# A selective-scan kernel on eight cores: dt_proj copied out of PSUM at once, one Silu stretch a slot, the softplus maximum within it

**Profile.** How to read it: one execution, slowest core, us unless ns; L and a number is a source line. 1 busy time by engine, 2 the same in 40 slices (tenths; PEclk the granted TensorE clock), 3 DMA queues, 4 the chain that set the end, 5 groups by cost and what they waited for, 6 DMA issues and landing times.

```text
span 3444.9 us, 37789 instructions; the slowest of 8 cores (3422.8 to 3444.9 us)
## 1 busy us (share of the span) xinstructions
PE 2510.5 (73%) x10048; PEld 978.9 (28%) x10048; DVE 2653.8 (77%) x1521; ACT 2199.7 (64%) x2873; POOL 2393.2 (69%) x760
## 2 busy tenths in 40 slices
PE   5985667766766777777767777777577765569999
PEld 2442222222222223222222223222122221124444
DVE  4238888888889887888889988999999999951111
ACT  5556888788757777777667777777556565531211
POOL 9307778777877776777778877888898898832122
PEclk9997888888877778777778888888777776669999
DMA  5863222222142212122332222222311120024443
GB/s 189 244 205 124 86 92 86 86 85 78 47 131 59 68 56 72 48 64 81 102 131 86 86 92 89 86 86 77 107 37 40 48 78 25 19 98 150 166 155 125
DMA packets 179078, 325.94 MB, mean 95 GB/s; under 512 B 79535, under 2 KB 96303, under 8 KB 173624
## 3 DMA queue, kind: packets, MB, share of 16 engines
q1 hardware_dynamic: 178872, 323.53, 29.8%
HBM read 226.87 MB, written 96.61 MB: 94 GB/s over the span
## 4 chain that ended last, share of the span: by engine, by line
PE 34%; DVE 29%; issue 17%; ACT 13%; POOL 3%; DMA 2%; DVEq 1%; ACTq 0%; SPq 0%; POOLq 0%
DVE hb L712 26%; PE psf L1044 11%; PE psf L1237 7%; ACT psf L897 4%; PE psf L1062 4%; PE psf L1107 4%; PE psf L1223 3%; PE psf L1098 3%; POOL pbf L1293 3%; ACT L897 2%; DVE yb L691 1%; ACT lnf L769 1%; ACT uc L828 1%; ACT L828 1%; ACT L818 1%
## 5 line engine op out<-in xcount | busy, mean ns | idle before, releaser
L1293 POOL TENSOR_TENSOR pbf<-wu,brep 128x2048 bf16<-128x2048 bf16 x512 | 2078.6, 4062 | 547.1 <-DVE hb L712 529.5
L712 DVE TENSOR_TENSOR_SCAN hb<-psf,hst,pbf 128x1024 bf16<-128x1024 f32 x768 | 1752.7, 2333 | 188.6 <-ACT psf L897 136.3
L897 ACT ACTIVATE psf<-dl,aneg 128x1024 f32<-128x1024 f32 x1024 | 1137.1, 1115 | 551.1 <-DVE hb L712 546.2
L1107 PE MATMUL psf<-hb,idb 128*128 128x512 bf16 x2048 | 730.8, 465 | 640.3 <-DVE hb L712 637.8
L712 DVE TENSOR_TENSOR_SCAN hb<-psf,pbf 128x1024 bf16<-128x1024 f32 x256 | 572.1, 2274 | 86.5 <-ACT psf L897 70.4
L1044 PE MATMUL psf<-xh,win 128*128 128x512 bf16 x2048 | 569.0, 437 | 22.2 <-ACT lnf L769 10.9
L1098 PE MATMUL psf<-uc,wdt 128*128 128x512 bf16 x2048 | 495.3, 398 | 12.4 <-ACT bsb L837 12.4
L1107 PEld LDWEIGHTS psf<-hb,idb 128*128 128x128 bf16 x2048 | 183.2, 105 | 1083.9 <-issue 1008.0
L1044 PEld LDWEIGHTS psf<-xh,win 128*128 128x128 bf16 x2048 | 224.0, 111 | 367.3 <-issue 218.3
L738 DVE TENSOR_TENSOR uc<-psf,uc 128x512 f32<-128x512 f32 x64 | 44.3, 692 | 337.1 <-PE psf L1241 337.1
L1304 POOL TENSOR_TENSOR uc<-uc 128x1024 f32<-128x1024 f32 x32 | 75.2, 2350 | 320.6 <-DVE uc L738 320.6
(11 more groups left out here) (79 smaller groups left out, 1855.7 us busy)
## 6 DMA issues: line engine op xcount, KB each, us to landing
win<-win_sp SPq DMA_DIRECT2D x48, 512.0 KB, 5.3
wdt<-wdt_sp SPq DMA_DIRECT2D x48, 512.0 KB, 4.8
wst<-wz_t SPq DMA_DIRECT2D x40, 512.0 KB, 4.6
sz_sp<-szo SPq DMA_DIRECT2D x128, 128.0 KB, 3.7
brep<-b_sp SPq DMA_DIRECT2D x16, 1024.0 KB, 10.5
szr<-sz_sp SPq DMA_DIRECT2D x64, 256.0 KB, 3.9
yb_sp<-yb SPq DMA_DIRECT2D x64, 256.0 KB, 3.2
brep<-yb_sp SPq DMA_DIRECT2D x32, 512.0 KB, 4.9
```

Source lines behind the costliest of these rows:

```text
L712: h.tensor_tensor_scan(hb[:, m % 8, :], dab[m % 2], pbf[:, m // 2 % 3, s % 2, :], 0.0 if c == 0 else hst[:, j, s:s + 1], ALU.mult, ALU.add ...
L897: h.activation(dab[m % 2], dl[:, q % 2, :], AF.Exp, scale=aneg[:, q % NJ, s:s + 1]).then_inc(a_da, 1)
L1107: x = h.matmul(yps[:, p * HT:(p + 1) * HT], idb[:], hb[:, m % 8, p * HT:(p + 1) * HT], start=False, stop=(s == S - 1))
L1293: h.tensor_tensor(pbf[:, m // 2 % 3], wu[:, q % 2, None, :].broadcast_to([128, 2, TS]), brep[:, 2 * k:2 * k + 2, :], ALU.mult).then_inc(g_ ...
```

**Starting point.**

| quantity | value |
|---|---|
| two times, us | 3431.64, 3577.44 |
| the profiled execution, us | 3446.43 |
| its span on the slowest core, us | 3444.9 |
| spans of the eight cores, us | 3422.8 to 3444.9 |
| PE busy | 2510.5 us, 73% |
| DVE busy | 2653.8 us, 77% |
| ScalarE (ACT) busy | 2199.7 us, 64% |
| GpSimd (POOL) busy | 2393.2 us, 69% |
| one GpSimd product (L1293), 512 in all | 4.06 us |
| one scan (L712), 1024 in all | 2.27 to 2.33 us |
| one decay (L897), 1024 in all | 1.12 us |

**Task.**

```python
xz = (layernorm(xn) * gamma + beta) @ in_proj_w      # 1024 -> 4096
u, z = split(xz)                                   # 2048 each
u = silu(causal_conv1d(u, conv_w, width 4) + conv_b)
B = (u @ x_proj_w)[..., 16:]
delta = softplus(u @ dt_proj_w + dt_proj_b)        # 2048 -> 2048
h = h * exp(delta * A) + (u * delta) * B           # a scan over time, 16 states
y = (sum over states of h + u * D) * silu(z)
s = y @ out_proj_w + xn
out = x + s * silu(tanh(xn @ W @ W1 @ W2 + bias))
```

**Patch.** dt_proj is copied from PSUM to `dl` with its bias by ScalarE (`dt_out`), soon after its products; softplus's three steps then work in SBUF on 1024 columns at once rather than on two halves, and DVE takes the maximum of the two SBUF tiles `dl` and `sp`. z is copied raw from PSUM to `zf` (`z_raw`), and its Silu (`z_silu`) is done in the next item's stretch, right behind that item's convolution (`v_out`). A class `Slot` holds the places of everything between the states, for PE, ScalarE and DVE. `nmr` of the layernorm moves from DVE to ScalarE, as two operations. `wdt` has one buffer instead of two, the layernorm tiles sit in other slots, and SyncE's DMAs are put into the new order.

```diff
-LNJ = (0, 1, 2, 3, 5, 8, 9, 11)
+LNJ = (0, 1, 3, 4, 9, 10, 12, 13)
...
+        self.p_d = 4 if last else 2 if spill else 1
+        self.a_d = self.p_d + 4
+        k = 1 if self.lt or last else 2
+        self.a_sp = tuple(self.a_d + k + i for i in range(3))
+        self.v_mx = 12 if last else 11 if spill else 10
+        self.p_t, self.a_xh, self.a_xn = 5, (9, 10), 11
+        k = 9 if self.lt else 8 if spill else 12 if two else 4
+        self.p_u, self.p_v = k, k + 2
+        self.a_u = 12 if self.lt else k + 3
+        self.a_v = 18 if two else 15 if self.lt else 14 if spill else 10
+        self.p_z = 16 if self.lt else 14 if spill else 10
+        self.a_z = 18 if self.lt else 17 if spill else 13
...
-            def delta(d, p):
-                h.wait_ge(a_ln, 2 * d + p + 1)
...
-                h.scalar_tensor_tensor(
-                    dl[:, d % 2, p * HT:(p + 1) * HT], bank(p, "d", d),
-                    prmv(P_DTB + d % NJ), sp[:, p, :], ALU.add,
-                    ALU.max).then_inc(b_sem(e_b, p, "d", d), 1)
+            def delta(d):
+                h.wait_ge(a_ln, d + 1)
+                h.tensor_tensor(dl[:, d % 2, :], dl[:, d % 2, :], sp[:],
+                                ALU.max).then_inc(v_dl, 1)
...
-                    if s == 6 and ln:
...
-                        h.tensor_scalar(nmr[:, n, :], rr[:, n, :],
-                                        st[:, n, 0:1], -1.0, ALU.mult,
-                                        ALU.mult).then_inc(v_mr, 1)
-                    if q + 1 < NQ and s in (9 + late, 10 + late):
-                        delta(q + 1, s - 9 - late)
+                    if q + 1 < NQ and s == sl.v_mx:
+                        delta(q + 1)
...
+            def z_raw(i, p):
+                filled(h, p, "z", i)
...
+                h.activation(zf[:, p, :], bank(p, "z", i),
+                             AF.Identity).then_inc(b_sem(e_b, p, "z", i), 1)
+            def z_silu(i):
...
+                h.activation(szo.rearrange("p a t -> p (a t)"),
+                             zf.rearrange("p a t -> p (a t)"),
+                             AF.Silu).then_inc(a_zs, 1)
...
+            def dt_out(d, p):
+                filled(h, p, "d", d)
...
+                h.activation(dl[:, d % 2, p * HT:(p + 1) * HT],
+                             bank(p, "d", d), AF.Identity,
+                             bias=prmv(P_DTB + d % NJ)).then_inc(
+                                 b_sem(e_b, p, "d", d), 1)
+            def sp_step(d, k):
...
+                    h.activation(sp[:], dl[:, d % 2, :], AF.Relu,
+                                 bias=cl(C_CL), scale=-1.0).then_inc(a_rl, 1)
...
+                    h.activation(sp[:], sp[:], AF.Exp, bias=cl(C_CL),
+                                 scale=-1.0).then_inc(a_ex, 1)
...
+                    h.activation(sp[:], sp[:], AF.Ln,
+                                 bias=cl(C_ONE)).then_inc(a_ln, 1)
...
                     if its and s == sl.a_v:
                         v_out(its[-1])
+                        if z_of(q) is not None:
+                            z_silu(z_of(q))
```

More of the change, by code:

```diff
@@ L37, in items, with __init__, z_of @@
     return [j + 1] if j < 15 else []
-def pending(q):
-    c, j = divmod(q - 1, NJ)
-    if q == 0 or c >= NCH - 1 or not items(j):
-        return None
-    return (c + 1) * NJ + items(j)[-1]
+class Slot:
+    def __init__(self, q):
+        c, j = divmod(q, NJ)
+        self.c, self.j, self.q = c, j, q
+        front = c < NCH - 1
+        self.its = [(c + 1) * NJ + i for i in items(j)] if front else []
+        self.ln = c < NCH - 2 and j in LNJ
+        self.lt = c < NCH - 2 and j in LNT
+        self.n = (c + 2) * TT + LNJ.index(j) if self.ln else None
+        self.nt = (c + 2) * TT + LNT.index(j) if self.lt else None
+        two = len(self.its) == 2
+        spill = front and j == 8
+        last = front and j == NJ - 1
+        self.p_d = 4 if last else 2 if spill else 1
[10 more added lines that the diff above has]
+        self.a_z = 18 if self.lt else 17 if spill else 13
+        self.two, self.spill, self.last = two, spill, last
+def z_of(q):
+    s = Slot(q)
+    if s.c == NCH - 1 or s.j == 0:
+        return None
+    if s.last:
+        return (s.c + 2) * NJ - 1
+    return s.its[0] - 1
 def bank_order():
@@ L70, in bank_order @@
             its = [(c + 1) * NJ + i for i in items(j)]
+            if j == 8:
+                yield "z", its[0] - 1
             for i in its:
@@ L73, in bank_order @@
                 yield "v", i
-                yield "z", i
+                if len(its) < 2 or i == its[0]:
+                    yield "z", i
         elif j in MJ:
@@ L408, in _ @@
                     h.dma_start(out=fb_sp, in_=fbr[1]).then_inc(d_fbs, 16)
[L409 to L421, removed]
             nst = 0
@@ L433, in stage, with store_wdt, store_wz @@
                 nst += 1
-            nxt = NJ + 1
+            stage(wdt_t[1][:, 0:D])
+            load_cd(NJ)
+            store_sz(NJ - 1)
+            h.wait_ge(v_cw, NJ + 1)
+            h.dma_start(out=wdt_sp[0], in_=wdt.rearrange(
+                "p k m -> p (k m)")).then_inc(d_wds, 16)
+            store_b(0)
+            for g in range(4):
+                load_b(0, g)
+            load_sz(0)
+            stage(wdt_t[1][:, D:2 * D])
+            store_ln(2 * TT - 1)
+            load_xh(1)
+            load_item(NJ)
+            def store_wdt(t):
+                h.wait_ge(a_wz, 2 * t)
+                h.dma_start(out=wdt_sp[t], in_=wdt.rearrange(
+                    "p k m -> p (k m)")).then_inc(d_wds, 16)
+            def store_wz(p):
+                h.wait_ge(a_wz, 30 + p + 1)
+                h.dma_start(out=wz_sp[p], in_=wcb[:]).then_inc(d_wzs, 16)
+            store_wdt(1)
             xnx = 2 * TT
@@ L444, in _ @@
                     stage(wz_t[pieces(q)[0]])
-                if c < NCH - 1 and j == 7:
-                    load_item(nxt)
+                if s.two:
+                    load_item(s.its[1])
+                if s.spill:
+                    load_cd(s.its[0])
                 if q:
@@ L449, in _ @@
                     load_sz(q)
[L450 to L465, removed]
+                if s.spill:
+                    store_sz(s.its[0] - 2)
+                if NJ <= q + 2 < NQ:
+                    filled(h, 1, "d", q + 1)
+                    h.wait_ge(d_wds, 16 * NJ)
+                    h.dma_start(out=wdt.rearrange("p k m -> p (k m)"),
+                                in_=wdt_sp[(q + 2) % NJ]).then_inc(d_wdt, 16)
+                if pieces(q):
+                    store_wz(pieces(q)[0])
+                    stage(wz_t[pieces(q)[1]])
+                if s.last:
+                    store_b(c + 1)
+                    for g in range(4):
+                        load_b(c + 1, g)
                 if xnx < NT and (j + 1) % NJ in LNJ:
@@ L468, in _ @@
                     xnx += 1
-                if pieces(q):
[L470 to L491, removed]
+                if s.lt:
+                    store_ln(s.nt)
+                if s.its and not s.lt and s.its[0] % NJ != NJ - 1:
+                    load_cd(s.its[0] + 1)
+                if z_of(q) is not None and not s.lt:
+                    store_sz(z_of(q))
+                if q + 2 < NJ:
+                    stage(wdt_t[q + 2][:, D:2 * D])
+                if pieces(q):
+                    store_wz(pieces(q)[1])
+                if s.its and s.lt and s.its[0] % NJ != NJ - 1:
+                    load_cd(s.its[0] + 1)
+                if z_of(q) is not None and s.lt:
+                    store_sz(z_of(q))
+                if s.its and s.its[-1] % NJ != NJ - 1:
+                    load_item(s.its[-1] + 1)
                 if c < NCH - 2 and j == NJ - 1:
@@ L495, in _ @@
                     load_cd((c + 2) * NJ)
[L496 to L499, removed]
+                if q + 2 < NJ:
+                    store_wdt(q + 2)
                 if c == NCH - 1:
@@ L691, in gate @@
                 h.tensor_tensor(yb[:], yps, szr[:], ALU.mult).then_inc(v_yb, 1)
-            for p in range(2):
-                delta(0, p)
+            delta(0)
             tile_xh(2 * TT - 1)
             for q in range(NQ):
[L697 to L700, removed]
+                sl = Slot(q)
+                c, j, n = sl.c, sl.j, sl.n
                 for s in range(S):
@@ L766, in tile_xh @@
                     dst = lnf[:, 0]
-                    h.wait_ge(d_xhs, 16 * (n - TT))
-                for k in range(NK):
+                    if k0 == 0:
+                        h.wait_ge(d_xhs, 16 * (n - TT))
+                for k in range(k0, k1):
                     i = h.activation(dst[:, k, :],
@@ L848, in sp_exp, with b_out @@
[L848 to L856, removed]
+            def b_out(c, p):
+                filled(h, p, "x", c)
+                if c:
+                    h.wait_ge(d_bst[p], 16 * c)
+                h.activation(bsb[:, p, :], bank(p, "x", c)[0:S, :],
```

(159 more changed lines are left out.)

161 lines of the change are left out of this document (52 added, 109 removed).

**Forecast.** DVE's scans set the pace, waiting for ScalarE's decays. 3432 - 125 (order in 48 slots, nmr's 33 included) + 26 (last chunk) = 3333 us, plus 12 for layernorm slots: 3345 us, range 3275 to 3435.

**After the run.** New time over old: 1.0115, so slower.

The changed kernel takes 3481.34 us (median); set against the kernel before on the same chip, the ratio is 1.0115, with a 95% interval of 1.0080 to 1.0151. Beside this result four times of the kernel before lie between 3431.6 and 3435.7 us; two more, 3445.4 and 3471.6 us, count in the ratio and lower it, and against the four alone the change is 1.4% slower. The profiled execution of the changed kernel has a span of 3479.8 us, that of before 3444.9.

A forecast was written before the change was run, and what follows sets the result against it.

The forecast's parts named there:

- The step that failed: In the 48 slots ahead, earlier-free PSUM and better order make ScalarE wait less for products: 2.6 us a slot, 125 us.
- the 3.8 us: Slot of the first three chunks, about 43.8 us, against the last chunk's 40: mostly DVE waiting for ScalarE's decays.
- 125 - 12 = 113: First three chunks: 125 us gained in 48 slots, less 12 us for slots with layernorm tiles.
- The maximum's hold: DVE's maximum, held by GpSimd's product like nmr, takes about 1.2 + 1.9 us, 1.65 us more than delta's two operations.
- The 12 us added for the slots with layernorm tiles: Added to 3333 us because the Silu stretch of these slots stands elsewhere.
- Nothing hides it: 26 us lost: In the last chunk no Silu stretch hides the maximum's extra 1.65 us: 16 slots lose 26 us.
- about 90 were forecast: Silu table loads on ScalarE removed by one Silu stretch a slot instead of two: 115 us.
- the 20 that the terms gave: ScalarE's sum hardly falls: 115 us of loads removed, some 135 us of copies added, perhaps 40 saved by merged softplus.
- The rival forecast of 3505 us: Maximum's 1.65 us on the path in all 64 slots, +106 us, only nmr's 33 gained; slower by over 2%: 0.10.
- 5.3 in the forecast: ScalarE's one Silu stretch in an ordinary slot, two loads and three activations: about 5.3 us.

**Why the prediction was wrong.**

The forecast was 3345 us, faster; measured were 3481 us, 1.15% slower. The main cause: ScalarE, which runs in order and makes the decays that the scans wait for, was given its new work at the wrong states of the slot. The same instructions, with dt_proj's copy and the maximum one state later and the item's work three states later in 23 slots, took 3362.9 us, 118 us less.

- **The cause of the slowdown.** The change reads dt_proj out of PSUM one state earlier than before, and the products aren't ready. They too had been put a state earlier in TensorE's queue, but that queue first waits for the previous slot's last step on DVE (the gate, `yb`): in an ordinary slot they started 2.66 us after it, where they had started 2.83 us after it before the change. ScalarE waited 180.6 us for them in all, with the next decay behind, where its first read of them had waited 49.2 us. With the copy one state later the wait was 44.8 us and the kernel took 3437.2 us, 1.0003 of the kernel before: nearly all of the loss. In 16 slots (those with a layernorm tile) this moved softplus too, and 24 of the 44 us came from there; 16 us came from the last chunk, where the copy alone moved. In the ordinary slots of the third chunk it gained nothing.

- **The step that failed.** The prediction said that PSUM would be free early, that ScalarE would wait less for products, and took 2.6 of 3.8 us off each of 48 slots, 125 us. Part of that was seen: the waits for u's products fell from 149.8 to 30.9 us. But the wait for dt_proj rose by 131.4 us and took it back. The prediction counted what the copies cost, 0.6 us each, and not whether their input was there when ScalarE reached them, nor how much other work it had in the same states. The first three chunks together became only some 10 us shorter (median of the cores), and in an ordinary slot of the third the scans' waits went from 4.03 to 3.76 us.

- **The rows behind the 3.8 us.** The stretch read for the last chunk (2300 to 2900 us) begins 140 us before it, and the other (1100 to 1700 us) lies where the profiled core had a lower TensorE clock than most others. Read slot by slot, the last chunk's slots took 38.3 to 39.9 us and not 40, the ordinary ones of the third chunk 42.3 to 43.1: a gap of about 4 us all the same.

- **Where the expected gain was.** In the six slots with two items, or at a chunk's end, the new order did win about 40 us. The rest was hidden by packing: softplus, two copies of u and the Silu stretch stood in states 7 to 10, while ScalarE waited about 1 us at most states after them. With dt_proj's copy and the maximum one state later the kernel took 3429.3 us, and an ordinary slot still 44.3 us. With the item's work put three states later as well, and nothing else altered, the slot took 41.0 us and the kernel 3362.9 us, 0.9758 of the kernel before. That is 18 us from the 3345 forecast, but by other terms: its first three chunks took some 93 us less than before (median of the cores), where the sum had 125 - 12 = 113, and the last one 13 us more, where the sum had 26.

- **The maximum's hold.** It was forecast at 1.2 + 1.9 = 3.1 us, from a 128x2 operation that had taken 2.09 us until GpSimd's product ended. It took 3.12 us in most slots and 2.84 us on average. In a slot of the last chunk a 4.05 us product that began at 2701.64 us ended at 2705.69, and the maximum issued at 2704.19 ended at 2706.77, 1.08 us after it; in the six slots where no product ran it took 1.20 us. The Trainium skill, page "SBUF — State Buffer", section "Who interferes with whom", says that a DVE instruction with two SBUF inputs contends with a GpSimd instruction that reads SBUF; these times agree. It was also right that the Silu stretch hides it in ordinary slots: moved one state on it took 1.20 us everywhere, 104.6 us less of DVE's time, but the kernel went only from 3481.3 to 3451.1 us. The 12 us added for the slots with layernorm tiles were too few: that shift of the maximum took 29 us off them.

- **The last chunk.** "Nothing hides it: 26 us lost" was the right direction, and DVE's busy time rose by 24.4 us (608.3 to 632.7). But the chunk lost 48.3 us. The rest is mostly the wait for dt_proj again: the scans' waits for ScalarE rose from 3.9 to 30.8 us, and fell to 11.9 with the copy one state later.

- **The z merge.** Table loads fell from 204 to 120 in the whole kernel, 84 fewer where about 90 were forecast, and ScalarE's busy time by 26.8 us, close to the 20 that the terms gave. With z put through Silu straight from PSUM again, as an experiment, the kernel took 3503.9 us, 22.5 us more, by a single time. The rival forecast of 3505 us, with the maximum on the path in every slot, came nearer to the time, but not for its reason: over the first three chunks together the slots got shorter, by some 10 us.

What stays open: with dt_proj's copy and the maximum moved, the last chunk still takes 629.8 us where the kernel before took 616.8. DVE is busy 607.0 us there, as before (608.3), so it is waiting again (20.5 us for ScalarE). About 11 of the 13 us are in its first nine slots, and eight of these also make products of the output weights (`ffn_w`), whose copies out of PSUM the change had moved too, one from behind state 2 to behind state 9, where softplus has just ended. No run moved them back, nor the full-width softplus steps, so which of the two costs the 13 us was not separated.

**What to carry to other kernels.**

When an engine that runs in order also makes what the pacing engine consumes, an operation added to it must be placed by two questions: is its input ready when the queue reaches it (here one state, 2.3 us, decided over 44 us, some of it through softplus, which moved along in 16 slots), and how much other work stands within the slack of the two buffers around it (here three states' shift of the same work gave 66 us). Look for the gain slot by slot: the wait that was seen in an ordinary slot cost nothing there, because the packed states behind it set the pace. Freeing a buffer earlier pays only if the reader arrives after the writer is done. An elementwise operation whose inputs move from PSUM to SBUF can get a new partner to wait for, so look at what GpSimd does at that moment, and count only the part that nothing else hides. And compare chunks between cores of like TensorE clock: the slowest cores of the two profiles showed a gain of 39 us in the second chunk, the medians of the cores 23.

**What the runs showed of the hardware.**

dt_proj's products themselves got slower: 388 to 389 ns each on cores 2 to 7 before, 410 to 414 ns on all cores after. Four stretches, with TensorE's granted clock in the third number from the end: before the change ahead of dt_proj and during its first half, then the same after it.

```profile
1953.00:1957.00 4.00, 4.00 (x15) 1.44 (x13) 4.00 (x4) 2.70 (x3) 3.57 (x2) 0.82 0.01 2
1959.80:1963.60 3.80, 3.80 (x19) 1.76 (x19) 3.20 (x2) 3.20 (x4) 1.01 (x2) 1.00 0.84 278
```

```profile
1980.00:1986.00 6.00, 1.41 (x4) 0.43 (x4) 6.00 (x4) 2.83 (x4) 5.58 (x2) 0.50 0.17 66
1987.50:1992.70 5.20, 5.20 (x19) 2.06 (x18) 5.20 (x3) 3.04 (x4) 3.64 (x2) 0.71 0.10 30
```

The first 16 products of dt_proj themselves, before and after (start, duration):

```profile
1959.84 3.62 PE L1098 MATMUL psf<-uc,wdt 128*128 128x512 bf16 x16
```

```profile
1987.50 5.09 PE L1174 MATMUL psf<-uc,wdt 128*128 128x512 bf16 x16
```

Before, z's products ran right up to the gate, and dt_proj's first 16 products took 3.62 us at full clock (1.00, 2.4 GHz). With z's products moved to the middle of the slot TensorE is busy 1.41 of 6 us there, at a granted clock of 0.50 (1.2 GHz), and the same 16 products then took 5.09 us at 0.71 on average. At the old speed ScalarE would have waited 1.47 us less of its 2.12 us in this slot (an estimate from these two times). It seems that moving products away made those that ScalarE waited for later; no run moved z's products back.

The Silu stretch was also cheaper than its parts: from the start of the first table load at 2006.15 us to the next decay at 2010.97 it took 4.82 us, against 5.3 in the forecast. Each load took 1.283 us, and the next activation began at its end. The Trainium skill, page "ScalarE: Activation LUTs", section "What ACT_TABLE_LOAD costs", gives about 1283 ns for the load, which agrees, and a further 1380 ns of drain for each switch, which this trace doesn't show.
